# A two-sequence transformer pipeline: own PSUM bank for the turned values, reordered maximum steps, exponentials ahead of decays, masks written by bank

### What is the reference?

```python
score = einsum('bhqd,bhkd->bhqk', q, k) / sqrt(8)            # both attentions
attn = softmax(where(causal, score, -inf)); out = einsum('bhqk,bhkd->bhqd', attn, v)
...
u, z = xn @ W_in.T                                            # Mamba, d_inner 256, 16 states
u = silu(conv4(u) + conv_b); dbc = u @ W_x.T
dt = softplus(dbc[..., :8] @ W_dt.T + dt_bias)
h = exp(dt * A) * h + dt * B * u                              # scan over 256 positions
y = (h * C).sum(states) + u * D; out = (y * silu(z)) @ W_out.T
```

### What was edited?

- The turned values of the first attention go to a ring of their own, on the bank `ps_bb`, which the back leaves unused during the chunk loop; those of the second attention stay in `sc`.
- The maximum steps of the first attention move: on TensorE all of them stand behind `project_in`, and the groups of the second sequence are spread to before `start_y`, behind the first six `attend` steps and to chunk 1; on VectorE all stand behind `convolve`, with two groups in chunk 0 and two in chunk 1; `second_part` of the second sequence stands ahead of the scan of chunk 2 instead of behind `times_c`.
- On ScalarE the first two exponentials stand ahead of the first `decays`, the third ahead of the second.
- In both attentions one matmul adds the mask to all heads of a PSUM bank, through a broadcast view, where there was one matmul for each head.

```diff
--- before.py
+++ after.py
@@ -176,12 +176,10 @@
     vt = [[("vT", a, s, half) for half in range(2)] for s in range(NSEQ)]
     mt = [("mT", a, s) for s in range(NSEQ)]
     if a == 0:
-        first = (smax[0] + smax[1][:2] + mt[:1] + smax[1][2:4] + probs[0][:6] + [vt[0][0]] + smax[1][4:]
-                 + probs[0][6:] + mt[1:])
-    else:
-        first = smax[0] + smax[1][:2] + mt[:1] + smax[1][2:] + mt[1:] + probs[0][:6] + [vt[0][0]] + probs[0][6:]
-    return (up + first + probs[1][:2] + [vt[0][1]] + probs[1][2:6]
-            + [vt[1][0]] + probs[1][6:] + [vt[1][1]])
+        return (up + smax[0] + mt[:1] + smax[1][:2] + probs[0][:6] + smax[1][2:4] + probs[0][6:] + smax[1][4:] + mt[1:]
+                + probs[1])
+    return (up + smax[0] + smax[1][:2] + mt[:1] + smax[1][2:] + mt[1:] + probs[0][:6] + [vt[0][0]] + probs[0][6:]
+            + probs[1][:2] + [vt[0][1]] + probs[1][2:6] + [vt[1][0]] + probs[1][6:] + [vt[1][1]])
 
 
 def build_program(nc, inp, out, pairs):
@@ -306,6 +304,7 @@
         bb = ring("bb", [ps_bb[:, :]],
                   ["xfT", "router0"] + [("down0", e) for e in range(E0)] + ["ynT", "dbc"]
                   + ["out", "yhT", "router1", "gT", "bias"] + [("down1", e) for e in range(E1)])
+        turned = (ring("vt", [ps_bb[:, :]], [("vT", 0, s, half) for s in range(NSEQ) for half in range(2)]), sc)
         bc = ring("bc", [ps_bc[:, :]],
                   [("up", e) for e in range(E0)] + ["u", "z", "dt", "y"] + [("gu", e) for e in range(E1)], quiet=["y"])
         PROBS = [("st", a, s, g) for a in range(2) for s in range(NSEQ) for g in range(H // 2)]
@@ -567,11 +566,14 @@
                 if s == 0 and g == 0:
                     pe.wait_ge(*stacked.at(it, STACK_DMAS * 16 * (a + 1)))
                 qt, heads, n = (1, range(4 * g, 4 * g + 4), S) if g < 4 else (0, range(8 * (g - 4), 8 * (g - 3)), P)
+                half = len(heads) // 2
+                q0 = s * S + qt * P
                 for j, h in enumerate(heads):
-                    q0 = s * S + qt * P
-
-                    mm(dst[:, (j + 1) * n - P:(j + 1) * n], identb[:, :], mask_qk[:, :],
-                       start=True, stop=False, skip_group_check=True)
+
+                    if j % half == 0:
+                        bank = dst[:, j * n:(j + half) * n].rearrange("p (h k) -> p h k", k=n)
+                        mm(bank[:, :, n - P:n], identb[:, :], mask_qk[:, :].unsqueeze(1).to_broadcast([P, half, P]),
+                           start=True, stop=False, skip_group_check=True)
                     last = mm(dst[:, j * n:(j + 1) * n], qs[0:KS, h, q0:q0 + P], ks[0:KS, h, s * S:s * S + n],
                               start=False, stop=True, skip_group_check=True)
                 last.then_inc(sc.sem_full(use), 1)
@@ -593,17 +595,18 @@
                 pe.wait_ge(*sc.emptied(it, use))
                 if g == 0:
                     pe.wait_ge(*max_in[s].at(it, 16 * (a + 1)))
+                masks = mask_kq[:, :].unsqueeze(1).to_broadcast([P, 2, P])
+                early, late = (dst[:, lo:lo + 2 * n].rearrange("p (h q) -> p h q", q=n) for lo, n in ((0, S), (2 * S, P)))
+                mm(early[:, :, 0:P], identb[:, :], masks, start=True, stop=False, skip_group_check=True)
+                mm(late, identb[:, :], masks, start=True, stop=False, skip_group_check=True)
                 for j in range(2):
                     h, s0 = 2 * g + j, s * S
-                    mm(dst[:, j * S:j * S + P], identb[:, :], mask_kq[:, :],
-                       start=True, stop=False, skip_group_check=True)
-                    mm(dst[:, j * S:(j + 1) * S], ks[0:KM, h, s0:s0 + P], qs[0:KM, h, s0:s0 + S],
+                    mm(early[:, j, :], ks[0:KM, h, s0:s0 + P], qs[0:KM, h, s0:s0 + S],
                        start=False, stop=True, skip_group_check=True)
                 for j in range(2):
                     h, s0 = 2 * g + j, s * S + P
-                    cols = dst[:, 2 * S + j * P:2 * S + (j + 1) * P]
-                    mm(cols, identb[:, :], mask_kq[:, :], start=True, stop=False)
-                    last = mm(cols, ks[0:KM, h, s0:s0 + P], qs[0:KM, h, s0:s0 + P], start=False, stop=True)
+                    last = mm(late[:, j, :], ks[0:KM, h, s0:s0 + P], qs[0:KM, h, s0:s0 + P],
+                              start=False, stop=True, skip_group_check=True)
                 last.then_inc(sc.sem_full(use), 1)
 
             def values(it, a, s, g):
@@ -632,16 +635,16 @@
 
                 use = ("vT", a, s, half)
                 pe.wait_ge(*am.released(it, (("pv", s, half), a)))
-                pe.wait_ge(*sc.emptied(it, use))
+                pe.wait_ge(*turned[a].emptied(it, use))
                 for qt in range(2):
                     for four in range(2):
-                        last = transpose(sc.buf(use)[:, (2 * qt + four) * P:(2 * qt + four + 1) * P],
+                        last = transpose(turned[a].buf(use)[:, (2 * qt + four) * P:(2 * qt + four + 1) * P],
                                          xnT[:, four * S + qt * P:four * S + (qt + 1) * P], ident[:, :])
-                last.then_inc(sc.sem_full(use), 1)
+                last.then_inc(turned[a].sem_full(use), 1)
 
             def out_turn(it, a):
 
-                pe.wait_ge(*sc.released(it, ("vT", a, NSEQ - 1, 1)))
+                pe.wait_ge(*turned[a].released(it, ("vT", a, NSEQ - 1, 1)))
                 pe.wait_ge(*am.emptied(it, ("oT", a)))
                 turn(xn, am.buf(("oT", a))).then_inc(am.sem_full(("oT", a)), 1)
 
@@ -809,29 +812,29 @@
                         front(v, 0)
 
                 back(nb_turn, "ynT", norm_b, 0)
-                front(max_pass, 0, 0, 0)
                 back(project_in, "u", 0)
-                front(max_pass, 0, 0, 1)
                 back(project_in, "z", DIN)
+                for g in (0, 1):
+                    front(max_pass, 0, 0, g)
+                back(project_x)
                 for g in (2, 3):
                     front(max_pass, 0, 0, g)
-                back(project_x)
+                back(project_dt)
                 for g in (4, 5):
                     front(max_pass, 0, 0, g)
-                back(project_dt)
-                front(max_pass, 0, 1, 0)
-                front(max_pass, 0, 1, 1)
                 front(max_turn, 0, 0)
+                for g in (0, 1):
+                    front(max_pass, 0, 1, g)
                 back(start_y)
-                front(max_pass, 0, 1, 2)
-                front(max_pass, 0, 1, 3)
                 for g in range(6):
                     front(attend, 0, 0, g)
-                for g in (4, 5):
+                for g in (2, 3):
                     front(max_pass, 0, 1, g)
 
                 for c, (g, d) in enumerate(chunks):
                     if c == 1:
+                        for g in (4, 5):
+                            front(max_pass, 0, 1, g)
                         front(max_turn, 0, 1)
                     for n in SCORES_AT[c]:
                         front(attend, 0, n // (H // 2), n % (H // 2))
@@ -1019,14 +1022,14 @@
             def normalise(it, a, s, half):
 
                 use = ("vT", a, s, half)
-                dve.wait_ge(*sc.filled(it, use))
-                pv = sc.buf(use)[:, 0:4 * P].rearrange("p (t h d) -> p t h d", t=2, d=STRIP)
+                dve.wait_ge(*turned[a].filled(it, use))
+                pv = turned[a].buf(use)[:, 0:4 * P].rearrange("p (t h d) -> p t h d", t=2, d=STRIP)
                 dve_a.note(V.reciprocal(recip[:, :, :], pv[:, :, :, HD]))
                 dve.wait_ge(*dve_a.now(it))
                 cols = slice(half * C // 2, (half + 1) * C // 2)
                 V.tensor_tensor(xn[:, 2 * s:2 * s + 2, cols].rearrange("p t (h d) -> p t h d", d=HD), pv[:, :, :, 0:HD],
                                 recip[:, :, :].unsqueeze(3).to_broadcast([P, 2, H // 2, HD]), ALU.mult)\
-                    .then_inc(sc.sem_free(use), 1)
+                    .then_inc(turned[a].sem_free(use), 1)
 
             def residual(it, dst, use, other):
 
@@ -1307,18 +1310,15 @@
 
                 back(statistics_twice, dve_b, x2, st_b, mv_b, ve_b, var_b)
                 back(apply_twice, 0, dve_b, x2, xl, nb, mv_b, rstd_b, rstd_s_b, norm_b)
-                for g in (0, 1):
+                back(convolve)
+                for g in range(4):
                     front(maximum, 0, 0, g)
-                back(convolve)
-                for g in (2, 3, 4):
+                back(softplus_x)
+                for g in (4, 5):
                     front(maximum, 0, 0, g)
-                front(maximum, 0, 0, 5)
-                back(softplus_x)
-                for g in (0, 1):
-                    front(maximum, 0, 1, g)
                 back(softplus_w)
                 front(second_part, 0, 0)
-                for g in (2, 3):
+                for g in (0, 1):
                     front(maximum, 0, 1, g)
                 back(softplus)
                 back(dt_u)
@@ -1327,15 +1327,15 @@
```

(17 more changed lines are left out.)

### What does the profiler show before the change?

One profiled execution on the slowest core, in us unless ns is written; L12 is line 12 of the kernel. 1 busy time (PEld: TensorE's weight loads), 2 busy tenths in 40 slices (PEclk: granted clock), 3 DMA queues, 4 the chain that ended last, 5 costly groups with the idle time before them and its releaser, 6 DMA issues.

```text
span 5032.0 us, 65437 instructions
## 1 busy us (share of the span) xinstructions
PE 3662.7 (73%) x22528; PEld 2433.0 (48%) x22528; DVE 3416.7 (68%) x5952; ACT 1774.9 (35%) x3155; POOL 599.0 (12%) x452
## 2 busy tenths in 40 slices
PE   3577768777686867768777686776867777687766
PEld 2344536455363544536445364543635545364533
DVE  2267577676867767676675867767576676866757
ACT  1233334333343333433333343332433333343333
POOL 0000202011020100202011020110202011020101
PEclk7677888878888877888888888887888788888878
DMA  4232230322312123230322312223230322303210
GB/s 87 32 67 61 32 98 7 76 49 51 79 28 79 26 58 72 32 99 4 78 50 49 81 22 71 40 57 73 32 93 9 70 59 40 90 15 74 42 41 31
DMA packets 119582, 270.97 MB, mean 54 GB/s; under 512 B 18442, under 2 KB 80034, under 8 KB 114466
## 3 DMA queue, kind: packets, MB, share of 16 engines
q1 hardware_dynamic: 119204, 266.14, 23.9%
HBM read 222.03 MB, written 44.04 MB: 53 GB/s over the span
## 4 chain that ended last, share of the span: by engine, by line
PE 47%; DVE 21%; DMA 13%; issue 9%; ACT 5%; SPq 3%; POOL 0%; DVEq 0%; ACTq 0%; POOLq 0%
PE ps_am L625 6%; PE ps_bb L792 5%; DVE sb_hst L1167 5%; PE ps_bc L746 4%; DMA sb_ks<-part_scratch 4%; DMA part_scratch<-sb_parts 4%; PE ps_sc L575 3%; PE ps_sc L573 3%; PE ps_sc L600 2%; PE ps_bc L768 2%; PE ps_bc L770 2%; PE ps_bc L769 2%; PE ps_am L627 2%; DMA sb_brow<-bc_scratch 2%; DVE sb_mx L1007 2%
## 5 line engine op out<-in xcount | busy, mean ns | idle before, releaser
L746 PE MATMUL ps_bc<-sb_hst,sb_ident 128*128 128x512 f32 x1024 | 618.0, 735 | 350.3 <-DVE sb_hst L1176 350.3
L1007 DVE TENSOR_REDUCE sb_mx<-ps_sc 128x4 f32<-128x1024 f32 (+1 forms) x384 | 458.6, 1219 | 361.2 <-PE ps_sc L575 360.5
L1167 DVE TENSOR_TENSOR_SCAN sb_hst<-sb_da,sb_dbu 128x1024 f32<-128x1024 f32 x256 | 599.2, 2341 | 68.1 <-PE ps_bc L746 64.4
L1439 ACT ACTIVATE sb_tmp<-ps_sc 128x768 f32<-128x768 f32 x512 | 413.5, 809 | 613.2 <-PE ps_sc L606 610.9
L573 PE MATMUL ps_sc<-sb_mask_qk,sb_identb 128*128 128x128 bf16 x2048 | 415.1, 264 | 166.6 <-DMA sb_ks<-part_scratch 91.2
L746 PEld LDWEIGHTS ps_bc<-sb_hst,sb_ident 128*128 128x128 f32 x1024 | 208.4, 226 | 657.7 <-DVE sb_hst L1176 490.9
L1653 POOL TENSOR_TENSOR sb_nb_acc<-sb_nb_acc,sb_brow 128x512 f32<-128x512 f32 x256 | 335.7, 1311 | 1222.2 <-ACT sb_brow L1552 1222.2
L1518 ACT ACTIVATE sb_da<-sb_dt,sb_decay 128x510 f32<-128x510 f32 x512 | 338.9, 710 | 383.1 <-DVE sb_hst L1167 376.1
L575 PE MATMUL ps_sc<-sb_ks,sb_qs 72*128 72x256 bf16 (+1 forms) x2048 | 431.0, 300 | 0.0
L625 PE MATMUL ps_am<-sb_tmp,sb_vaug 128*32 128x256 f32 x2048 | 344.3, 413 | 107.3 <-ACT sb_tmp L1439 97.1
L792 PE MATMUL ps_bb<-sb_down,sb_hst 128*128 128x128 f32 x2048 | 306.3, 295 | 119.0 <-DVE sb_hst L1259 106.3
(11 more groups left out here) (209 smaller groups left out, 6834.8 us busy)
## 6 DMA issues: line engine op xcount, KB each, us to landing
sb_brow<-bc_scratch SPq DMA_DIRECT2D x128, 512.0 KB, 3.7
part_scratch<-sb_parts SPq DMA_DIRECT2D x288, 128.0 KB, 2.4
sb_qs<-part_scratch SPq DMA_DIRECT2D x128, 256.0 KB
sb_ks<-part_scratch SPq DMA_DIRECT2D x128, 256.0 KB
sb_x_yn<-bc_scratch SPq DMA_DIRECT2D x64, 512.0 KB, 4.2
sb_nb_acc<-bc_scratch SPq DMA_DIRECT2D x64, 512.0 KB, 4.6
sb_xin<-in_x SPq DMA_DIRECT2D x16, 256.0 KB, 2.9
sb_qs<-part_scratch SPq DMA_DIRECT2D x32, 128.0 KB
```

Of the source, the lines that this page charges most:

```text
L746: last = mm(bc.buf("y")[:, d * T:(d + 1) * T], ident[:, :], hsr.buf(use)[:, j * T:(j + 1) * T], start=False, stop=(g == NCH - 1 and j == 1))
L1007: V.tensor_reduce(mx[:, 2 * s + qt, h0:h0 + 2 * T // n], sc.buf(use).rearrange("p (h k) -> p h k", k=n), AX.X, ALU.max, negate=True).then_ ...
L1167: V.tensor_tensor_scan(hsr.buf(use), dar.buf(use), dbr.buf(use), 0.0, ALU.mult, ALU.add)\
L1439: A(pr.buf(use), sc.buf(use)[:, 0:768], ACT.Exp, scale=SCALE).then_inc(sc.sem_free(use), 1)
```

### How fast was the old version?

| | before |
|---|---|
| median of 3 runs | 5038.15 us (5028.47 to 5040.48) |
| profiled execution, its own time | 5033.77 us |
| span of the profile | 5032.0 us |
| PE busy | 3662.7 us (73%) |
| PE weight loads busy | 2433.0 us (48%) |
| DVE busy | 3416.7 us (68%) |
| ACT busy | 1774.9 us (35%) |
| POOL busy | 599.0 us (12%) |
| chain that ended last | PE 47%, DVE 21%, DMA 13%, issue 9%, ACT 5% |
| granted TensorE clock, mean | 0.83 of full speed |

### What happened to the run time?

The edit saved 2.3% of the run time.

The changed kernel takes 4920.72 us (median of 4 runs, 4909.56 to 4929.35) against 5034.4 us of the kernel before beside it: ratio 0.9773, 95% interval 0.9747 to 0.9799. The profiled execution took 4909.56 us, the shortest of the four, so what is read from its trace is on the large side: 124.2 us between the two spans against 113.7 us between the two medians.

The account below looks back on a forecast made before the run. VectorE's order of work was taken to set the pace, with waits in each of 15 joint passes. 2.3 + 2.5 + 6.5 - 2.4 = 8.9 us a pass, times 15 is 134 us: about 4905 us, range 4845 to 4985.

Parts of the forecast that it names:

- The projection starts at once: Ahead of the Mamba part: the projection no longer waits behind a maximum step needing the stacked keys; 2.3 us a pass.
- Two groups ahead of start_y: VectorE's 3.33 us wait for maximum groups filled behind start_y shrinks, as two now stand ahead; 2.5 us a pass.
- The exponentials run some 7 us ahead: ScalarE takes exponentials before its 8.15 us wait for dt, so the first attention runs some 7 us ahead.
- the sum of +6.5 - 2.4: Chunk loop, per pass: 6.5 us gained of 8.2 us in two waits, against 2.36 us for two maximum groups entering.
- The way to a slower kernel that I had named: Attends 6 and 7 queue behind maxima, delaying sum_y and next scans some 4 us a pass; 5100 us; slower had 0.05.
- The cause given for the loop: Early exponentials make the 3.79 us scan wait of chunk 2 and 4.38 us turned-values wait around chunk 4 go or shrink.
- The bank of its own "helps there": In the loop, scores no longer wait for a normalisation; no size of its own was given.
- The masks, counted as nothing: Mask matmuls stream at the pace of their columns, which stay the same; little gain, nothing counted.

### Why was the prediction right?

The forecast was 4905 us, from 8.9 us a pass; the kernel took 4920.72 us, 113.7 us less than before, or 7.6 us for each of 15 passes. The profiled execution, which was the shortest, shows 8.53 us a pass, and the marks below are from it. The main cause of the 113.7 us: waits of VectorE went, by an order in which the Mamba part no longer stands behind maximum steps of the other item, together with first exponentials that fill ScalarE's wait for dt. The two work as a pair: with the old order alone put back the kernel took 4991.3 us, with the exponentials alone put back 4978.58 us, with both put back 5006.2 us, 85.5 us above the changed kernel. The other 29.9 us are what the own bank and the masks by bank bring on the old order (5006.2 us against 5036.06 us).

The time came close in part by luck: the loop's own sum was too large, its waits went by another cause than the one I gave, and the start of the projection got help from an earlier landing of the stacked keys, which was not in the sum.

- **The projection starts at once: 2.3 us were counted; the place alone is worth less.** The u projection moved from 7.20 to 5.10 us behind the start of the Mamba part, 2.1 us, and the convolution gained 3.0 us, since a maximum stood right before it on VectorE as well. But with only this part put back the two marks went back by 1.2 and 1.5 us, and the kernel took 4945.56 us, 1.65 us a pass more. The rest of the gain there was already had in the old order with the own bank and the masks by bank (convolution at 11.57 instead of 12.92 us), as the stacked keys land earlier.
- **Two groups ahead of start_y: 2.5 us were counted, up to 3.0 us came.** The gain grows from 3.0 us at the convolution to 6.0 us when dt is made; the 3.33 us wait there is gone from the trace. Some 0.7 to 1.0 us of it may be the higher granted clock of that one execution (0.84 from 10 to 25 us behind the mark, against 0.78 to 0.79 in three others with the same steps there). This part of the order was not put back by itself.
- **The exponentials run some 7 us ahead: 8.4 us.** The first one moved from 44.41 to 36.03 us; with the exponentials alone put back it came at 39.32 us, so the larger part is the earlier dt. Its table load took 1.28 us in either kernel; the Trainium skill, "ScalarE: Activation LUTs", section "What ACT_TABLE_LOAD costs", gives about 1283 ns for the load, and the trace agrees. What changed is that the load now falls in the wait for dt instead of behind it.
- **The loop: the sum of +6.5 - 2.4 = 4.1 us was too large; it was 2.5 us.** This is the step that was mis-sized. The wait of the scan of chunk 2 went in full (3.80 to 0.00 us, mean of 14 passes) and that for the turned values ahead of chunk 4 nearly (4.37 to 0.46 us), 7.7 us instead of the 6.5 I counted. But I took the cost of two maximum groups in the loop as their own 2.36 us only. They stand in chunk 0, and TensorE fills them behind six attends that are not yet done: a new wait of 3.31 us (mean) stands before them. 7.7 - 2.4 - 3.3 = 2.0 us, and smaller waits in chunk 1 make up the rest. Of the 6.0 us in hand at chunk 0, 0.3 us were left at chunk 1. The way to a slower kernel that I had named is a neighbour of this and did not come: there the sum and the next scans were to wait for attends that queue behind the maxima, while here the maxima wait for attends, and the scan of chunk 2 waits for nothing.
- **The cause given for the loop, that early exponentials remove its two waits: wrong.** With the exponentials put back behind the decays the two waits were still gone or short (0.00 and 0.81 us); with the old order put back and the exponentials early they were 5.35 and 4.35 us. What fits is the place of the maxima: in the old order the scores of attends 6 and 7 need ring buffers of two maxima that VectorE takes in chunk 1, in the new order of two that it takes in chunk 0. What the early exponentials give is a shorter wait in chunk 0, 3.40 us instead of 6.71 us.
- **The bank of its own "helps there": hardly.** With the turned values back in the shared ring, and the first normalisation moved up so that the ring can turn, the kernel took 4928.0 us, 7.3 us more, with ranges that overlap. With own bank but the old order and late exponentials, waits of 3.76 and 4.06 us still stood in the loop. The order of the steps removed them, not the bank.
- **The masks, counted as nothing: a little in the new order.** With one mask matmul for each head the kernel took 4929.24 us, 8.5 us more, at the edge of what the runs resolve. A group of scores streams in 0.654 us instead of 0.674 us. In the old order they should do more, as the stacked keys land earlier with them and a step ahead of the projection waits for these; the masks alone on the old order were not run.

What stays open is how the 29.9 us split between the own bank and the masks by bank, as neither was put alone on the old order, and why SyncE issues the last of the stacked parts 0.8 us earlier with the masks by bank.

### What carries over to other kernels?

In a kernel with one in-order list for each engine, look for the step of the other stream that waits for something late (here a DMA) and stands before a step that is ready: moving it behind lets the ready step go, and pays where its own result isn't due. Here two maximum steps behind the projection and the convolution were worth 1.65 us a pass. The Trainium skill says that the queues of ScalarE, VectorE and GpSimd are strict FIFO and that matmuls keep their order ("PSUM — Partial Sum Buffer", section "Engine vs sequencer instructions"); the traces agree, with decays that could run and stood 5.27 us of a scan behind exponentials that could not. When a step moves into a busy loop, cost it with the wait for its input, not with its duration alone: 2.35 us of maxima brought 3.40 us of waiting. Look for the cause of each wait with one part put back at a time: both waits in the loop were forecast to go by the early exponentials and went by the order. And undo changes both alone and in pairs: 70.6 and 57.9 us alone were 85.5 us together.

### What I had not expected of the hardware

The granted clock can make a small change in TensorE's work look large or small in one pass. From the table by stretch, the two groups of maxima behind project_x, first in the changed kernel, then with the masks undone (columns: stretch, its length, busy time of each engine with instructions, granted clock, DMA share, GB/s):

```profile
2678.20:2679.63 1.43, 1.43 (x13) 1.09 (x13) 0.56 (x1) 0.59 (x1) 0.00 (x0) 1.00 0.00 0
```

```profile
2693.67:2696.06 2.39, 2.39 (x18) 1.84 (x17) 0.89 (x1) 0.59 (x1) 0.00 (x0) 0.58 0.12 27
```

The columns are the same, 1.43 against 2.39 us; the clock was at 2.4 GHz in the first and mostly at 1.2 GHz in the second, though TensorE had been busy with project_x before both. As means of 14 passes the same stretch was 1.87 and 2.24 us (from its first mask to project_dt), at granted clocks of 0.81 and 0.65. With the own bank undone, where these matmuls are those of the changed kernel, it was 2.39 us at 0.59. So the difference goes with the clock and not with the form of the masks, and neither one pass nor one execution is enough to judge such a change.
